# Layer 2 of a mixture-of-experts pair: one shared job moved from front to back, a longer ring for fetched rows, seven scatters moved earlier

**Profiler page.** One profiled execution on the slowest core, in us unless ns is written; L12 is line 12 of the kernel. 1 busy time (PEld: TensorE's weight loads), 2 busy tenths in 40 slices (PEclk: granted clock), 3 DMA queues, 4 the chain that ended last, 5 costly groups with the idle time before them and its releaser, 6 DMA issues.

```text
span 1441.0 us, 31353 instructions
## 1 busy us (share of the span) xinstructions
PE 1292.9 (90%) x10776; PEld 1023.5 (71%) x10776; DVE 1103.4 (77%) x2382; ACT 1011.9 (70%) x1894; POOL 782.8 (54%) x854
## 2 busy tenths in 40 slices
PE   5599899999997599999999988997799999999992
PEld 5487678888786467777777766675577878777882
DVE  7767786666887589989988888875477666778894
ACT  1476478888886287777787766686578888878651
POOL 2577228852666345655632322786815870577586
PEclk9999999999999599999999999999889999999996
DMA  9714347766674454554443433450246765676222
GB/s 282 229 47 163 137 129 223 215 188 197 195 214 145 156 164 136 165 165 135 164 147 121 147 118 97 164 181 31 73 125 186 225 195 171 193 205 193 75 78 71
DMA packets 206045, 225.06 MB, mean 156 GB/s; under 512 B 17856, under 2 KB 160576, under 8 KB 205888
## 3 DMA queue, kind: packets, MB, share of 16 engines
q1 hardware_dynamic: 147264, 168.51, 37.8%
q0 software_dynamic: 16384, 33.59, 7.7%
q10 hardware_dynamic: 42240, 20.98, 4.9%
HBM read 132.29 MB, written 90.72 MB: 155 GB/s over the span
## 4 chain that ended last, share of the span: by engine, by line
PE 30%; DVE 12%; issue 9%; ACT 5%; DMA 5%; POOL 3%; ACTq 0%; DVEq 0%; POOLq 0%; SPq 0%
PE psum L1325 5%; PE psum L1360 5%; PE psum L1345 5%; DMA ring<-y_slots,slot 3%; DVE ret_masked L1652 2%; PE psum L1400 2%; ACT ffn_h L643 2%; DVE ffn_h_hi L1034 2%; POOL x_slots L1111 2%; PE psum L500 1%; PE psum L1296 1%; DMA y_slots<-ffn_y_rows 1%; PE psum L502 1%; PE psum L501 1%; PE psum L519 1%
## 5 line engine op out<-in xcount | busy, mean ns | idle before, releaser
L1151 POOL DMA_INDIRECT ring<-y_slots,slot x256 | 289.6, 1131 | 198.2 <-DMA y_slots<-ffn_y_rows 99.9
L1036 DVE TENSOR_TENSOR ffn_h_lo<-ffn_h,ffn_h_hi 128x1024 fp32r<-128x1024 f32 x224 | 274.5, 1226 | 7.8
L643 ACT ACTIVATE ffn_h<-psum,ffn_w_up 128x512 f32<-128x512 f32 (+1 forms) x384 | 214.6, 615 | 15.9 <-PE psum L502 11.1
L1111 POOL DMA_INDIRECT x_slots<-ffn_xn_late,slot x120 | 150.3, 1252 | 133.0 <-DVE slot L933 97.0
L1026 DVE TENSOR_TENSOR ffn_x_lo<-psum,ffn_x_hi 128x512 fp32r<-128x512 f32 x112 | 77.3, 690 | 171.8 <-ACT ffn_x_hi L618 171.7
L1499 ACT ACTIVATE ret_absed<-ret_masked 128x1536 f32<-128x1536 f32 x128 | 189.8, 1482 | 1.5 <-PE psum L1360 0.4
L1493 ACT ACTIVATE ret_masked<-psum 128x256 f32<-128x256 f32 x256 | 98.2, 383 | 120.3 <-DVE ret_masked L1652 119.4
L1652 DVE TENSOR_TENSOR ret_masked<-psum,ret_mask 128x512 f32<-128x512 f32 x256 | 172.7, 675 | 10.7 <-PE psum L1325 10.6
L1111 POOL DMA_INDIRECT x_slots<-xn_early,slot x128 | 139.5, 1090 | 43.5 <-issue 36.6
L1034 DVE CAST ffn_h_hi<-ffn_h 128x1024 fp32r<-128x1024 f32 x224 | 155.4, 694 | 4.4 <-PE psum L521 4.1
L500 PE MATMUL psum<-ffn_x_hi,ffn_w_up 128*128 128x512 f32 (+1 forms) x384 | 141.0, 367 | 17.2 <-DVE ffn_x_lo L1026 15.1
(11 more groups left out here) (211 smaller groups left out, 3046.9 us busy)
## 6 DMA issues: line engine op xcount, KB each, us to landing
ffn_w_up<-up_rows SPq DMA_DIRECT2D x96, 514.0 KB
qk_copies<-ret_parts SPq DMA_DIRECT2D x128, 256.0 KB
ret_qk<-qk_copies SPq DMA_DIRECT2D x32, 1024.0 KB, 5.4
ffn_xj<-x_slots SPq DMA_DIRECT2D x80, 256.0 KB, 4.4
y_slots<-ffn_y_rows ACTq DMA_DIRECT2D x80, 256.0 KB
x_slots<-ffn_y_rows SPq DMA_DIRECT2D x42, 256.0 KB, 4.0
up_rows<-ffn_w_down SPq DMA_DIRECT2D x8, 512.0 KB, 4.3
ring<-y_slots,slot POOLq DMA_INDIRECT x256, 3.2
```

The costliest lines, as they stand in the source:

```text
L643: last = act.activation(to[:, cols], up_ps[c % UP_RING][:, cols], ACT.Gelu_apprx_tanh, bias=added[:, c:c + 1])
L1036: dve.tensor_tensor(h_lo[s][:], buf[:], h_hi[s][:].bitcast(F32), ALU.subtract).then_inc(lo_done, 1)
L1111: pool.indirect_dma_start(m["x_slot_rows"][half], slots_of(q, k), share_rows(n) if q == 2 else xn_rows(n), None)\
L1151: pool.indirect_dma_start(ring[:, k % G_RING, :], None, m["y_slot_rows"][q % 2][0:SHARE_JOBS[q] * JOB, :], slots_of(q, at))\
```

**Starting point.**

- median of three runs: 1444.86 us (1444.82 to 1448.54)
- profiled execution: 1442.79 us, span 1441.0 us
- busy over the span: PE 90%, DVE 77%, ACT 70%, POOL 54%
- 1007 to 1047 us, the first shared jobs of layer 2: PE busy 26.97 of 40 us, POOL 32.68, granted clock 0.82
- 1267 to 1353 us, first part's rows combined: PE busy 82.38 of 86 us, DVE 70.54, POOL 61.60
- 1353 to 1415 us, last shared jobs: PE busy 61.22 of 62 us, DVE 57.36, POOL 47.30
- 1415 to 1441 us, after the last job: PE busy 0.91 of 26 us, DVE 8.26, POOL 15.06
- whole span, GpSimd's indirect fetches (256): 289.6 us busy, 1131 ns each, 3.2 us median from issue to landing

**Computes.**

```python
def moe(xf):                                     # xf: 8192 x 128, layer-normed
    shared = gelu(xf @ Wfc_s + bfc_s) @ Wproj_s + bproj_s
    probs = softmax(xf @ Wr)                     # 8 experts
    topk_p, topk_i = top_k(probs, 2)
    topk_p = topk_p / topk_p.sum(-1, keepdims=True)
    routed = sum(gate[:, e:e+1] * (gelu(xf @ Wfc[e] + bfc[e]) @ Wproj[e] + bproj[e]) for e in range(8))
    return shared + routed                       # gate: topk_p at topk_i, else 0
x = x + 0.5 * moe(layernorm(x))
x = x + retention(layernorm(x))                  # 16 heads, decay mask, gated output
x = x + 0.5 * moe(layernorm(x))
```

**Patch.** The second layer starts with three shared jobs and ends with thirteen. Its fetched rows go round 20 places: the ring's eight and twelve blocks of `xn_early`, those that the three first shared jobs have read. Each place has a semaphore of its own. Seven of the last 24 scatter columns are issued between GpSimd's operations in the retention's last chain, four before the last gates and three after the last refinement; three more follow the row scale of tile 14, fourteen that of tile 15. VectorE combines four rows of the first part a job, not five, from job 29 on; the second part starts at job 47 as before.

```diff
--- before.py
+++ after.py
@@ -55,12 +55,15 @@
 TURN_AT, SPLIT_AT = (1, 1), 4
 COUNT_AT, PLACE_AT = (12, 5), (14, 6)
 ROUTING_STEPS = ({10: 7, 11: 7, 13: 1, 15: 12, 16: 12, 17: 12}, {3: 6, 4: 8, 5: 1, 6: 17, 7: 19})
-SHARED_FIRST = (TILES, 4)
+SHARED_FIRST = (TILES, 3)
 BESIDE = (HALF_TILES, TILES - 2)
+DEAD_ROWS = SUB * SHARED_FIRST[1]
+LATE_RING = G_RING + DEAD_ROWS
 RESTORED = (14, 15, 8, 9, 10, 11, 12, 13)
 LATE_SEQS, LATE_BY = 28, 4
 LATE_COUNT, LATE_PLACE, LATE_SCATTER = 23, 24, 26
 LATE_SHARES = (0, 3, 6, 8)
+LAST_SCATTERS = (4, 3, 3)
 LATE_STEPS = {**{(22, p): 2 for p in range(7)}, (23, 6): 1, (24, 3): 1, (24, 6): 2, (24, 7): 4, (25, 0): 4, (25, 1): 4,
               (25, 2): 4, (25, 3): 3, (25, 4): 3, (25, 5): 2, (25, 6): 2, (25, 7): 3}
 CAUSAL = 3 * P
@@ -211,6 +214,7 @@
     down_half, y_taken, y_turned = sem("down_half"), sem("y_taken"), sem("y_turned")
     rows_done, y_stored, x_updated = sem("rows_done"), m["y_stored"], sem("x_updated")
     scattered, gathered, combined = [sem(f"scattered{i}") for i in range(2)], m["gathered"], sem("combined")
+    gathered_late = m["gathered_late"]
     STATS = 2 * SUB
     counted_here = {"updates": 0, "combined": 0}
 
@@ -252,6 +256,15 @@
     def share_of(k):
 
         return next((q, k - gathers(q // 2, q % 2)[0]) for q in range(4) if k in gathers(q // 2, q % 2))
+
+    def in_ring(k):
+
+        at = k - gathers(1, 0)[0]
+        if at < 0:
+            return ring[:, k % G_RING, :], gathered[k % G_RING], k // G_RING
+        place = at % LATE_RING
+        row = ring[:, place, :] if place < G_RING else xn_rows(place - G_RING)
+        return row, gathered_late[place], at // LATE_RING
 
     def block_and_choice(k):
 
@@ -1011,11 +1024,12 @@
     def combine(dve, k):
 
         n, choice = block_and_choice(k)
-        dve.wait_ge(gathered[k % G_RING], 16 * (k // G_RING + 1))
+        row, landed, lap = in_ring(k)
+        dve.wait_ge(landed, 16 * (lap + 1))
         dve.wait_ge(x_updated, counted_here["updates"])
         if choice:
             dve.wait_ge(combined, k)
-        dve.scalar_tensor_tensor(x[:, n, :], ring[:, k % G_RING, :], gate[:, choice, n:n + 1], x[:, n, :],
+        dve.scalar_tensor_tensor(x[:, n, :], row, gate[:, choice, n:n + 1], x[:, n, :],
                                  ALU.mult, ALU.add).then_inc(combined, 1)
         counted_here["combined"] = k + 1
 
@@ -1113,11 +1127,18 @@
 
     def late_rest(pool):
 
-        at = LATE_SHARES[-1] * (SEQS - LATE_SCATTER)
-        for t in range(BESIDE[1], TILES):
-            row_scale(pool, 1, t)
-            scatter_rows(pool, 2, range(at, at + 8) if t < TILES - 1 else range(at + 8, COLUMNS[2]))
+        row_scale(pool, 1, BESIDE[1])
+        last_scatter(pool, 2)
+        row_scale(pool, 1, BESIDE[1] + 1)
+        scatter_rows(pool, 2, range(last_from(3), COLUMNS[2]))
         pool_gaps(pool, 2)
+
+    def last_from(part):
+
+        return LATE_SHARES[-1] * (SEQS - LATE_SCATTER) + sum(LAST_SCATTERS[:part])
+
+    def last_scatter(pool, part):
+        scatter_rows(pool, 2, range(last_from(part), last_from(part + 1)))
 
     def pool_scatter(pool, q):
         scatter_rows(pool, q, range(COLUMNS[q]))
@@ -1146,10 +1167,13 @@
 
         q, at = share_of(k)
         pool.wait_ge(y_stored, 16 * sum(SHARE_JOBS[:q + 1]))
-        if k >= G_RING:
+        row, landed, lap = in_ring(k)
+        late = k - gathers(1, 0)[0]
+        if G_RING <= k and late < G_RING:
             pool.wait_ge(combined, k - G_RING + 1)
-        pool.indirect_dma_start(ring[:, k % G_RING, :], None, m["y_slot_rows"][q % 2][0:SHARE_JOBS[q] * JOB, :], slots_of(q, at))\
-            .then_inc(gathered[k % G_RING], 16)
+        elif late >= LATE_RING:
+            pool.wait_ge(combined, k - LATE_RING + 1)
+        pool.indirect_dma_start(row, None, m["y_slot_rows"][q % 2][0:SHARE_JOBS[q] * JOB, :], slots_of(q, at)).then_inc(landed, 16)
 
     return {"sync_load": sync_load, "sync_jobs": sync_jobs, "sync_store": sync_store, "sync_end": sync_end,
             "tensor_route": tensor_route, "tensor_jobs": tensor_jobs, "scalar_route": scalar_route, "scalar_jobs": scalar_jobs,
@@ -1158,7 +1182,7 @@
             "gathers": gathers, "late_turn": late_turn, "late_score": late_score, "late_place": late_place, "late_cleared": late_cleared,
             "late_placed": late_placed, "late_take": late_take, "late_vector": late_vector, "late_stats_of": late_stats_of, "late_scatter": late_scatter,
             "late_scale": late_scale,
-            "vector_resume": vector_resume, "late_rest": late_rest}
+            "vector_resume": vector_resume, "late_rest": late_rest, "last_scatter": last_scatter}
 
 
 def retention_programs(nc, m, late):
@@ -1802,8 +1826,10 @@
         for b in range(seqs):
             sequence(b, b % 2)
         refine_root(seqs - 2)
+        late["last_scatter"](pool, 0)
         apply_gates(seqs - 1, 1)
         refine_root(seqs - 1)
+        late["last_scatter"](pool, 1)
 
     return {"sync_load": sync_load, "sync": sync, "tensor": tensor, "scalar_prepare": scalar_prepare, "scalar": scalar,
             "vector_prepare": vector_prepare, "vector": vector, "gpsimd": gpsimd, "x_updated": x_updated}
@@ -1840,6 +1866,7 @@
         m = {
             "sem": sem, "bank": bank, "placed": placed, "ret_updated": sem("ret_x_updated"),
             "y_stored": sem("y_stored"), "gathered": [sem(f"gathered{i}") for i in range(G_RING)],
+            "gathered_late": [sem(f"gathered_late{i}") for i in range(LATE_RING)],
             "x": sb("x", [P, BLOCKS, P]),
             "up_shared": sb("up_shared", [P, 2, HID], F32R),
             "down_hi": sb("down_hi", [P, EX, HID], F32R), "down_lo": sb("down_lo", [P, EX, HID], F32R),
@@ -1899,13 +1926,13 @@
         def _(dve):
             def in_jobs(layer):
                 first_gather = SHARED_FIRST[layer] + SHARE_JOBS[2 * layer] + 4
-                last_gather = SHARED_FIRST[layer] + JOBS + 3
+                last_gather = SHARED_FIRST[layer] + JOBS + 4
 
                 def meanwhile(i):
                     if i == first_gather:
                         ffn["vector_gates"](dve, 2 * layer)
                         ffn["vector_gates"](dve, 2 * layer + 1)
-                    for k in spread(gathers(layer, 0), i, first_gather, 4 + layer):
+                    for k in spread(gathers(layer, 0), i, first_gather, 4):
                         ffn["combine"](dve, k)
                     if layer == 1:
                         for k in spread(gathers(1, 1), i, last_gather, 4):
```

**Effect.** Run time went down by 1.1%.

The changed kernel takes 1429.63 us (median of four runs, 1428.8 to 1434.35), the kernel before 1445.99 us (median of four; three of them gave the 1444.86 us that the forecast counts from): ratio 0.9891, 95% interval 0.9865 to 0.9918, 16.4 us less. The profiled execution of the changed kernel took 1429.11 us, its span is 1427.3 us, 13.7 us shorter than before.

A forecast was written before the change was run, and what follows sets the result against it. Layer 2 was taken as bound by TensorE's wait for GpSimd's scatters at its start and by GpSimd's fetches and VectorE's combining at its end. From 1444.86 us, -0.5 - 2 - 9 = -11.5 gave 1433 us, range 1427 to 1440.

The forecast's parts named there:

- The tail: End of layer 2: about seven fetches fewer left after the last job, at 1.26 us each, end about 9 us earlier.
- the last routed store comes one job earlier: End of layer 2: the second half's fetches, which began at 1347.64, begin about 6.5 us earlier.
- the stand of 4.02 us before the full ring: End of layer 2: the 4.02 us for which the full ring of eight held GpSimd go.
- eight or nine remain instead of 15: End of layer 2: fetches still to be issued at 1415, 15 before the change, eight or nine after.
- GpSimd's own pace, not the ring: End of layer 2: GpSimd's pace still limits the end; combining 20 rows already there would take about 7.4 us.
- The middle: Jobs 30 to 44: four rows a job and a 20-row ring remove short waits for fetched rows, -2 us.
- The start: Start of layer 2: scatters end earlier, but TensorE arrives earlier and still waits some 8 us; net -0.5 us.
- the scatters end 7 us earlier: Start of layer 2: seven of 24 scatters move into the retention's last chain, about 1.4 us each, ending some 7 us earlier.
- TensorE arrives a job, 6.5 us, earlier: Start of layer 2: one shared job less in front, so TensorE comes about 6.5 us earlier and still waits some 8 us.
- The way to the other side: Start to end: gates held back, longer TensorE stand, more combining and slowed fetches give 1451 us; slower had chance 0.05.
- seven scatters in the retention's last chain hold back the gates: Before layer 2: the early scatters push the gates and the retention's end back by some 4 us.
- the combining beside two more jobs: Layer 2: combining beside two more jobs, together with TensorE's longer stand, costs another 4 us.

**Why the prediction was right, and where one of its terms was not.**

**The outcome and its main cause.** The forecast was 1433 us, in a range of 1427 to 1440, from three terms: -0.5 us at the start of layer 2, -2 in the middle, -9 behind the last job, -11.5 in all. Measured are 1429.63 us for 1445.99, and in the two profiles -1.2 us for jobs 0 to 34 of layer 2, -5.2 for jobs 34 to 46, nothing for jobs 46 to 55, and -9.3 from there to the last fetch, -15.7 in all (cut at the start of VectorE's `ffn_x_lo` of a job). The main cause is the ring of 20 places in the place of 8. Behind the last job 8 fetches remain instead of 15, at 1.26 us each, 9.3 us. With the ring put back to eight and all else as changed the kernel took 1437.38 us instead of 1429.63, and 15 fetches were left again, 32.90 us from job 55 to the last fetch instead of 23.60. The ring needs the thirteenth shared job at the back for all of this: with four shared jobs first and twelve last it was 28.61 us, 4.3 of the 9.3 us gained. The earlier scatters carry nearly as much: with them alone put back the kernel took 1436.90 us, and the intervals of the two ratios overlap (0.9919 to 0.9959 and 0.9903 to 0.9943), so that the timed runs do not say which of the two weighs more; in the profiles the way from job 0 to the last fetch grows by 8.5 and by 6.7 us. Most of what the scatters give is lost again at the start, because one shared job was moved away from there, below.

**The tail: right in size and in its parts, silent on a condition.** The prediction said that the last routed store comes one job earlier, that the stand of 4.02 us before the full ring goes, that the two together are seven fetches, and that eight or nine remain instead of 15. Eight remained. The parts come out too: the longer ring with the jobs left in place takes 15 to 12 (scatters moved and four rows a job as well), the moved job takes 12 to 8, 5.0 us. What the prediction did not say is that the second part needs the first. With the store a job earlier and a ring of eight, 15 fetches remained as before: eight places fill in 11.5 to 12 us, and the rest of any head start is spent before a full ring. In the kernel with the ring of eight and five rows a job GpSimd stood for 10.49 us there, where before the change it had stood for 4.02; the 6.5 us more are the job that the store came earlier. The prediction's other statement holds: GpSimd's own pace, not the ring, limits the end now. After 1336.34 us it stands before no fetch for longer than the 0.31 us that lie between any two.

**The middle: the term that was mis-sized, 5.2 us and not 2.** The prediction took the gain from TensorE's idle time between 1267 and 1353 us, 3.6 of 86 us. That is no bound. The rows of jobs 34 to 46, before and changed (length, then busy time of PE, PEld, DVE, ACT and POOL with their instructions, granted clock, share of the DMA engines, GB/s):

```profile
1260.83:1344.24 83.41, 79.78 (x429) 66.48 (x428) 69.52 (x118) 66.09 (x131) 62.40 (x55) 0.98 0.63 183
```

```profile
1261.59:1339.79 78.20, 77.20 (x416) 64.36 (x415) 67.36 (x108) 64.19 (x123) 55.11 (x46) 1.00 0.59 173
```

TensorE's idle time falls by 2.6 us (3.63 to 1.00), and its busy time for as many jobs by 2.6 as well (79.78 to 77.20). Most of both comes from one place. VectorE waited there for three fetched rows one after another (1.57, 0.70 and 1.15 us) and only then rounded the next job's rows; TensorE stood for 2.61 us, and behind that the granted clock was down: 0.62, 0.50, 0.50 and 0.68 in the four us from 1278 to 1282, and 1.00 before and after. The kernel before:

```profile
1277.90 0.52 PE L500 MATMUL psum<-ffn_x_hi,ffn_w_up 128*128 128x512 f32 x1 [2.61 <-DVE ffn_x_lo L1026]
```

```profile
1274.00:1280.00 6.00, 3.39 (x17) 2.76 (x17) 3.83 (x7) 2.07 (x4) 4.48 (x6) 0.85 0.78 228
1280.00:1286.00 6.00, 6.00 (x28) 4.72 (x26) 3.72 (x9) 5.23 (x12) 4.78 (x5) 0.86 0.25 58
```

The changed kernel in the same two windows:

```profile
1274.00:1280.00 6.00, 5.53 (x29) 4.33 (x28) 4.44 (x6) 5.22 (x11) 4.78 (x5) 1.00 0.69 197
1280.00:1286.00 6.00, 6.00 (x42) 5.51 (x41) 5.41 (x10) 5.12 (x11) 4.78 (x5) 1.00 0.72 192
```

By an estimate the lower clock cost 6 x 0.15 + 6 x 0.14, about 1.7 us; with the 2.6 us of standing that is 4.3 of the 5.2, and the rest stays open. VectorE's waits for rows, 7.3 us in all in that stretch, gave the better upper bound. Their cause took two parts together: GpSimd needed 7.1 us for five fetches there (the median; 6.4 to 8.6), a job lasts about 6.5, and eight places hold too little to bridge it. Five rows a job with 20 places gave 78.18 us for jobs 34 to 46, four rows with eight places 78.16, five rows with eight places 83.79, the kernel before 83.41. Either half of the change would have been enough here.

**The start: the right sum of two large terms that were not looked at apart.** The prediction said that the scatters end 7 us earlier, that TensorE arrives a job, 6.5 us, earlier, and still waits 8 us, net -0.5. The last scatter was issued 6.6 us earlier, the wait was 8.24 us (before 8.64), and jobs 0 to 34 took 1.2 us less, which is hardly more than their spread between profiles. What the net hid is that the moved job and the moved scatters work against each other here. With the scatters moved alone, four shared jobs still in front, TensorE has nothing to wait for, the jobs up to 34 take 12.6 us less, and the kernel before comes to 1435.06 us (its own median in that session was 1447.96). The fourth shared job moved to the back makes the hole anew: with that one part undone the changed kernel took 1422.49 us, 7.1 us less than with it, 11.8 lost at the start for 5.0 won in the tail. A wait costs more than its length. In the kernel before the wait of 8.64 us costs the 12.6 us that moving the scatters takes away, with every job and every routing step in the same place, so 4.0 us lie on top of it; 2.9 of them are there by the second routed job. While TensorE stood, its granted clock fell to half, 1.2 GHz, and it stayed there as the engine set in again. The kernel before, where TensorE sets in at 1047.03 us:

```profile
1043.00:1052.00 9.00, 4.97 (x16) 4.29 (x17) 1.62 (x3) 2.61 (x6) 5.94 (x1) 0.50 0.53 153
```

From 1047 to 1054 us the granted clock was 0.57, and 1.00 in the same window without the wait. By an estimate that is 7 x 0.43, 3.0 us, the greater part of the 4.0. In the changed kernel 3.6 us lie on top of the 8.24, and the clock was 0.74 from 1040.47 to 1047 us, about 1.7 us by the same estimate; what the rest of its 3.6 us is, no run separates. With the scatters put back the wait was 15.76 us, 7.5 longer, and the piece only 6.5 longer, so what lies on top did not grow with the wait. The transposes of the first routed job took 1.12 us behind the wait and 0.60 without it. The Trainium skill, "TensorE: Matmul & The Clock Gate", Part 1, says that the clock has two states, 1.2 and 2.4 GHz, set by how busy the engine has been; the trace agrees with its 1.12 against 0.60 us.

**The way to the other side.** The prediction feared that seven scatters in the retention's last chain hold back the gates. They did not. From the start of the refinement before them (995.61 us, before 994.79) to the gates (1001.85, before 1001.21) it took 6.24 us with four scatters in between and 6.42 without. From the gates to job 0 it took 13.07 us for 11.75 before, but 13.14 in the kernel with the scatters put back alone, so that these 1.3 us are not the scatters' either. The prediction also counted the combining beside two more jobs; for the first part it is three, 18 jobs for 15.

**What to carry to other kernels.**

A deeper buffer and an earlier start are worth little apart where the producer is about as slow as the consumer: ask how much of a head start the buffer can hold, and count what is left to produce at the end. Before work is moved out from in front of a wait, look at what else shortens that wait. If the wait can be closed, the work that fills it is free where it stands, and opening the wait again costs its length and the restart behind it. TensorE's idle time in a stretch is no bound on what the stretch can give, for behind a wait its busy time grows too; the distance between the same operation of two jobs, start to start, counts both. The number of matmuls in a window does not measure it: jobs 34 to 46 have 429 in the one kernel and 416 in the other.

**What the runs showed of the hardware that was not expected.**

GpSimd's time to issue a fetch depends on what runs beside it. Behind the last job all eight take 0.95 to 1.01 us. Beside the last shared jobs of the changed kernel the same four lengths come round with every job:

```profile
1397.73 0.96 POOL L1176 DMA_INDIRECT xn_early<-y_slots,slot  x1 [0.30 <-DVE x L1032]
1398.99 1.06 POOL L1176 DMA_INDIRECT xn_early<-y_slots,slot  x1 [0.31 <-issue]
1400.36 1.67 POOL L1176 DMA_INDIRECT xn_early<-y_slots,slot  x1 [0.30 <-issue]
1402.33 1.57 POOL L1176 DMA_INDIRECT xn_early<-y_slots,slot  x1 [0.30 <-issue]
1404.20 0.96 POOL L1176 DMA_INDIRECT xn_early<-y_slots,slot  x1 [0.31 <-DVE x L1032]
```

From 1397.73 to 1404.20 it is 6.47 us for four fetches, just the job's length, so GpSimd neither gains nor loses on four rows a job there: its lead of rows stays what it was when those jobs began. At 1.26 us each, the pace behind the last job, it would have fetched one more a job. The Trainium skill, "GPSIMD Engine Reference", section 1 (Specifications), says that GpSimd shares its SBUF interfaces with VectorE and contends with its instructions in a two-port mode or with two SBUF inputs. VectorE's `ffn_h_lo<-ffn_h,ffn_h_hi`, the rounding rest of the hidden values, 128x1024 with two inputs, bears this out in part. In the changed kernel from 1200 us on all 45 fetches of over 1.5 us lie over such an operation for 0.72 us or more, and none of the 59 of up to 1.01 us for more than 0.34. It is not the whole of it, since ten of 1.02 to 1.47 us lie over one for 0.78 to 0.80 us. The CAST to `ffn_h_hi` beside it, which has one input, is not what slows them: 16 of the short ones lie over it for more than 0.6 us. The combining has two inputs as well, a row and `x`, of 128x128, and slowed none: it ran from 1413.10 to 1417.68 us beside fetches of 0.96 to 1.01 us. Why the one slows a fetch and the other does not, no run here shows; it is read from where the operations lie, and no run took one of them away.
